# A deep-and-cross recommender kernel: the logit kept as a column across partitions, and stored from there

### What is the reference?

```python
x0 = jnp.concatenate([u, it, num_vec, cat_vec], axis=-1)     # (1024, 2624)
x = x0
for i in range(4):
    x = x0 * (x @ Wc[i] + bc[i]) + x                         # Wc[i] (2624, 2624)
h = jax.nn.relu(x0 @ W0 + b0)                                # W0 (2624, 1024)
for i in range(3):
    h = jax.nn.relu(h @ Wh[i] + bh[i])                       # Wh[i] (1024, 1024)
return jax.nn.sigmoid(jnp.concatenate([x, h], axis=-1) @ Wf + bf)   # (1024, 1)
```

### What does the change do?

`part` gets a ninth column and is cleared at the start. The last chunk to be summed (3) writes its sum into column 8; columns 0 to 7 are reduced before it into `others`. The sigmoid then takes column 8 as input and `others` as bias, on 128 partitions, and the store writes one value from each partition. All six small matmuls' call sites of the row form go, at L3's tile 6 and at the end.

```diff
--- before.py
+++ after.py
@@ -182,7 +182,7 @@
 BANK_AFTER = {"Mb": 1, "H1b": 5, "H2a": 6}
 LOGIT_OUT = {("N3", 7): [6], ("L3", 2): [7], ("L3", 11): [0], ("L3", 12): [1], ("L3", 13): [4]}
 LOGIT_AT_END = [5, 2, 3]
-DENSE_LOGIT = ("L3", 6)
+LOGIT_LAST = 3
 FW_HEADS = {("NM", 1): ("N0", 0, 6), ("L0", 1): ("NM", 0, 2), ("N3", 5): ("N3", 2, 4), ("N3", 6): ("N3", 0, 2)}
 FW_RESTS = {("NM", 2): ("N0", 0, 6), ("L0", 1): ("NM", 0, 2), ("N3", 5): ("N3", 2, 4), ("N3", 6): ("N3", 0, 2)}
 FW_NO = {"N0": [1, 2, 3, 4, 5, 6], "NM": [7, 8], "N3": [11, 12, 9, 10, 13, 14]}
@@ -269,7 +269,7 @@
         marks, sel = part_of("marks"), sb("sel", [P, N_HB, P], f32r)
         idx, idx_ok = part_of("idx").bitcast(i32), sb("idx_ok", [P, NF], i32)
         idx_c, idx_f = part_of("idx_c").rearrange("p (k n) -> p k n", k=3), sb("idx_f", [P, 3, NF])
-        part, total, res = sb("part", [P, 8]), sb("total", [P, 1]), sb("res", [1, P])
+        part, others, res = sb("part", [P, 9]), sb("others", [P, 1]), sb("res", [P, 1])
         one, warm = sb("one", [1, 1]), sb("warm", [1, 1])
         ps = ctx.enter_context(nc.psum_tensor("ps", [P, 8, BANK], f32))
 
@@ -293,8 +293,8 @@
         s_fw_hi, s_fw = sem("s_fw_hi"), sem("s_fw")
         s_x, s_x_kept, s_relu = sem("s_x"), sem("s_x_kept"), sem("s_relu")
         s_y_sum, s_y, s_y_kept = sem("s_y_sum"), sem("s_y"), sem("s_y_kept")
-        s_part, s_total, s_logit, s_res, s_stored = sem("s_part"), sem("s_total"), sem("s_logit"), sem("s_res"), sem("s_stored")
-        s_chain = sem("s_chain")
+        s_part, s_others, s_res, s_stored = sem("s_part"), sem("s_others"), sem("s_res"), sem("s_stored")
+        s_chain, s_zero = sem("s_chain"), sem("s_zero")
         block = ctx.enter_context(nc.Block())
 
         def slot(buf, i, a, b, where=slice(0, P)):
@@ -341,7 +341,7 @@
                     src = stream[AT_STREAM[i] + P * a:AT_STREAM[i] + P * b].rearrange("(p c) -> p c", p=P)
                     sp.dma_start(slot(raw, i, a, b), src).then_inc(loaded(i, a)[0], 16)
             sp.wait_ge(s_res, 1)
-            sp.dma_start(out.rearrange("p c -> c p"), res[:]).then_inc(s_stored, 16)
+            sp.dma_start(out, res[:]).then_inc(s_stored, 16)
             sp.wait_ge(s_stored, 16)
 
         @block.gpsimd
@@ -449,8 +449,9 @@
                     act.wait_ge(*loaded(i, a))
                     nc.scalar.copy(slot(w_hi, i, a, b), slot(raw, i, a, b)).then_inc(s_hi, 1)
 
-            act.wait_ge(s_logit, 1)
-            nc.scalar.activation(res[:], ps[0:1, TURN_BANK, 0:P], ACT.Sigmoid).then_inc(s_res, 1)
+            act.wait_ge(s_others, 1)
+            act.wait_ge(s_part, 8)
+            nc.scalar.activation(res[:], part[:, 8:9], ACT.Sigmoid, bias=others[:]).then_inc(s_res, 1)
 
         @block.vector
         def _(dve):
@@ -506,10 +507,13 @@
                 if c == 0:
                     dve.wait_ge(s_x, 3 * N_CROSS)
                 dve.wait_ge(s_pe, chunk_done("L3", c))
+                k = 8 if c == LOGIT_LAST else c
                 nc.vector.scalar_tensor_tensor(x[:, a:b], ps[:, c, 0:b - a], 1.0, x[:, a:b],
-                                               ALU.mult, ALU.mult, accum_out=part[:, c:c + 1]).then_inc(s_part, 1)
+                                               ALU.mult, ALU.mult, accum_out=part[:, k:k + 1]).then_inc(s_part, 1)
 
             nc.vector.memset(one[:], 1.0).then_inc(s_one, 1)
+            nc.vector.memset(part[:], 0.0).then_inc(s_zero, 1)
+            dve.wait_ge(s_zero, 1)
             dve.wait_ge(s_small, 16)
             size, top, base = (idx_c[:, k] for k in range(3))
             n, wrap, at_row = (idx_f[:, k] for k in range(3))
@@ -565,9 +569,10 @@
                                             ALU.subtract).then_inc(s_lo, 1)
 
             for c in LOGIT_AT_END:
+                if c == LOGIT_LAST:
+                    dve.wait_ge(s_part, 7)
+                    nc.vector.tensor_reduce(others[:], part[:, 0:8], mybir.AxisListType.X, ALU.add).then_inc(s_others, 1)
                 cross_logit(c)
-            dve.wait_ge(s_part, 8)
-            nc.vector.tensor_reduce(total[:], part[:, 0:N_CROSS], mybir.AxisListType.X, ALU.add).then_inc(s_total, 1)
 
         @block.tensor
         def _(pe):
@@ -692,10 +697,6 @@
                                          start=True, stop=True).then_inc(s_num_mm, 1)
                 for kind, q in TURNS.get(at, []):
                     transposes(kind, q)
-                if at == DENSE_LOGIT:
-                    pe.wait_ge(s_part, 2)
-                    for k in (N_CROSS, N_CROSS + 1):
-                        nc.tensor.matmul(ps[0:1, TURN_BANK, 0:P], part[:, k:k + 1], ident, start=(k == N_CROSS), stop=False)
                 if at in SPREAD_PE:
                     c = SPREAD_PE[at]
                     pe.wait_ge(s_relu, RELU_NO["H0b"])
@@ -817,9 +818,6 @@
                             product(i, c, lo, pos, heads, off)
                 rest_products(i)
 
-            pe.wait_ge(s_total, 1)
-            nc.tensor.matmul(ps[0:1, TURN_BANK, 0:P], total[:], ident, start=False, stop=True).then_inc(s_logit, 1)
-
 
 def kernel(**inputs):
     import numpy as np
```

### Where does the old version spend its time?

One profiled execution on the slowest core, in us unless ns is written; L12 is line 12 of the kernel. 1 busy time (PEld: TensorE's weight loads), 2 busy tenths in 40 slices (PEclk: granted clock), 3 DMA queues, 4 the chain that ended last, 5 costly groups with the idle time before them and its releaser, 6 DMA issues.

```text
span 414.1 us, 4579 instructions; the slowest of 8 cores (412.7 to 414.1 us)
## 1 busy us (share of the span) xinstructions
PE 380.1 (92%) x1806; PEld 321.7 (78%) x1806; DVE 331.6 (80%) x254; ACT 275.1 (66%) x240; POOL 53.3 (13%) x37
## 2 busy tenths in 40 slices
PE   0769589999989999999998999999999998899997
PEld 0547279987969998997886998989987766587886
DVE  2568778777797986888979698688778998798896
ACT  3566665655657675758866575875967885667774
POOL 3888860000000001001110000200000000000000
PEclk9998779999999999999998999999999999999999
DMA  8999999999999999999999999999999999999990
GB/s 227 314 335 333 329 327 348 342 346 335 334 344 330 348 350 337 344 348 333 322 330 346 346 348 337 347 345 337 346 319 341 337 348 327 342 344 345 344 305 26
DMA packets 18430, 135.45 MB, mean 327 GB/s; under 512 B 2421, under 2 KB 2822, under 8 KB 5990
## 3 DMA queue, kind: packets, MB, share of 16 engines
q1 hardware_dynamic: 17486, 134.19, 95.9%
q0 software_dynamic: 896, 0.92, 1.0%
q10 hardware_dynamic: 28, 0.05, 0.0%
HBM read 135.03 MB, written 0.13 MB: 326 GB/s over the span
## 4 chain that ended last, share of the span: by engine, by line
PE 56%; DMA 28%; DVE 8%; ACT 6%; issue 1%; SPq 0%; ACTq 0%; DVEq 0%
PE ps L643 53%; DMA raw<-stream 28%; DVE w_lo L564 6%; ACT w_hi L450 5%; PE ps L594 1%; DVE xT_hi L481 1%; DVE x L492 1%; PE ps L601 1%; ACT xT_hi L388 1%; ACT wfh L397 0%; PE ps L705 0%; PE ps L765 0%; PE ps L698 0%; PE ps L615 0%; DVE x L509 0%
## 5 line engine op out<-in xcount | busy, mean ns | idle before, releaser
L564 DVE TENSOR_TENSOR w_lo<-raw,w_hi 128x2624 fp32r<-128x2624 f32 (+11 forms) x163 | 291.8, 1828 | 70.2 <-ACT w_hi L450 67.4
L450 ACT CAST w_hi<-raw 128x2624 fp32r<-128x2624 f32 (+11 forms) x163 | 243.8, 1530 | 95.0 <-DMA raw<-stream 92.9
L643 PE MATMUL ps<-w_hi,xT_hi 128*128 128x438 f32 (+3 forms) x252 | 60.4, 374 | 1.1 <-ACT w_hi L450 1.1
L643 PE MATMUL ps<-w_lo,xT_hi 128*128 128x438 f32 (+3 forms) x252 | 58.4, 365 | 1.4 <-DVE w_lo L564 1.4
L643 PE MATMUL ps<-w_hi,x0T_hi 128*128 128x512 f32 (+4 forms) x194 | 57.2, 372 | 0.9 <-ACT w_hi L450 0.9
L643 PE MATMUL ps<-w_hi,xT_lo 128*128 128x438 f32 (+3 forms) x252 | 58.0, 364 | 0.0
L643 PE MATMUL ps<-w_hi,x0T_lo 128*128 128x512 f32 (+4 forms) x194 | 56.3, 367 | 0.0
L643 PE MATMUL ps<-w_lo,x0T_hi 128*128 128x512 f32 (+4 forms) x194 | 50.3, 371 | 1.7 <-DVE w_lo L564 1.7
L643 PEld LDWEIGHTS ps<-w_lo,xT_hi 128*128 128x128 f32 (+1 forms) x252 | 45.7, 188 | 6.2 <-DVE w_lo L564 3.6
L643 PEld LDWEIGHTS ps<-w_hi,xT_hi 128*128 128x128 f32 (+1 forms) x252 | 45.6, 192 | 6.1 <-issue 2.1
L643 PEld LDWEIGHTS ps<-w_hi,xT_lo 128*128 128x128 f32 (+1 forms) x252 | 47.0, 191 | 2.8
(11 more groups left out here) (73 smaller groups left out, 170.7 us busy)
## 6 DMA issues: line engine op xcount, KB each, us to landing
raw<-stream SPq DMA_DIRECT2D x60, 1312.0 KB
raw<-stream SPq DMA_DIRECT2D x27, 1024.0 KB
raw<-stream SPq DMA_DIRECT2D x6, 1313.0 KB
raw<-stream SPq DMA_DIRECT2D x4, 1280.0 KB
raw<-stream SPq DMA_DIRECT2D x8, 512.0 KB, 16.2
raw<-stream SPq DMA_DIRECT2D x3, 656.0 KB
raw<-stream SPq DMA_DIRECT2D x2, 867.0 KB
raw<-stream SPq DMA_DIRECT2D x4, 352.0 KB, 14.7
```

Of the source, the lines that this page charges most:

```text
L450: nc.scalar.copy(slot(w_hi, i, a, b), slot(raw, i, a, b)).then_inc(s_hi, 1)
L564: nc.vector.tensor_tensor(slot(w_lo, i, a, b), slot(raw, i, a, b), slot(w_hi, i, a, b), ALU.subtract).then_inc(s_lo, 1)
L643: return nc.tensor.matmul(ps[:, ph.bank0 + c, 0:n], st[where, pos, :], moving[where, a:a + n], start=start, stop=stop, skip_group_check=ph ...
```

### How long did it take before?

| | |
|---|---|
| median of three runs | 423.98 us (415.24 to 424.75) |
| the profiled execution | 416.57 us, span 414.1 us on its slowest core |
| spans of all cores | 412.7 to 414.1 us |
| TensorE busy | 380.1 us, 92% |
| VectorE busy | 331.6 us, 80% |
| ScalarE busy | 275.1 us, 66% |
| DMA, mean | 327 GB/s, 135.45 MB |
| the chain that ended last | PE 56%, DMA 28%, DVE 8%, ACT 6%, issue 1% |

### What happened to the run time?

The kernel now needs 2.4% more time.

The changed kernel took 425.51 us (median of six runs, 423.57 to 434.02). The kernel before, run beside it, took 419.68 us (median of six, 414.35 to 425.16). The ratio uses the undisturbed runs of each kernel alone (three of the kernel before, 414.35 to 415.37 us, and five of the changed one, 423.57 to 425.67 us) and so says more than the two medians: it is 1.0236, with a 95% interval of 1.0216 to 1.0257, slower by 2.4% or about 10 us. The prediction was 416.3 us and a range that ended at 424.2.

What follows compares the result with a forecast made beforehand. It took the end as one serial chain behind a weight stream hardly touched. Chain -0.65, early turn -0.1, store +0.5 made about -0.25 us or nothing visible: from 416.57 to 416.3 us, range 413.8 to 424.2 us.

Steps and rivals of the forecast that it cites:

- the price of the store: Final store at the kernel's end: 128 pieces of 4 bytes, eight packets of about 74 ns per engine, 0.5 us dearer.
- The strongest way to slower: Final store: all 128 pieces go through one DMA engine in turn, 9.5 us, time 425.5 us; held unlikely, slower 0.04.
- The chance of 0.04: Whole kernel: the chance given to slower, beside 0.93 for within 2% and 0.03 for faster.
- The range: Whole kernel's time: 413.8 to 424.2 us, set by the spread of the runs before (415.24 to 424.75), not the change.
- The chain before the store: Kernel's end: reduce and turning matmuls leave the serial chain, so the sigmoid starts near 411.7 instead of 412.34, 0.65 us less.
- the reduce of the other columns: Before the last sum: its 0.16 us fits in VectorE's 0.56 us of idling, so it costs nothing.
- the early turning matmuls: TensorE at 381 us: removing 0.60 us of work mostly lengthens a later wait for VectorE; gain counted as 0.1 us.
- The wait that it read: At 404.06 us: TensorE had caught up with VectorE and waited, so most of the early turn's gain would go there.

### Why was the prediction wrong?

**The main cause: the store.** One store of 128 adjacent pieces of 4 bytes took 6.6 to 13.3 us from its issue to the core's end, where the one piece of 512 bytes before took 1.5 us. With this store alone put into the kernel before, the ratio to it was 1.0251 (1.0217 to 1.0285). With a one-piece store put back into the changed kernel it was 0.9986 (0.9970 to 1.0002). The whole change stood at 1.0236.

**The step that failed: the price of the store.** The prediction gave the 128 pieces 0.5 us more than the one piece; the runs showed 5 to 12 us more. It took the price from the gathers, which look up the table rows at the start: 74 ns for each packet on a DMA engine. The count was right: 144 packets appear, 128 pieces and 16 more, and all had moved 1.1 us after the issue. The packet price was too high, as these held an engine for about 8.7 ns each, where the gathers' were 1 KB in the mean (0.92 MB in 896). But engine time is not what a store at the end of a program waits for. It waits for its completion signal, and on core 5 the DMA engines were idle for 11.8 us between the last packet and the landing. The gathers could not show this cost: they write 256-byte rows to the core's own memory (SBUF), not 4-byte neighbours to HBM. The Trainium skill describes this wait in "DMA: Bandwidth & Descriptors", under "Anatomy of one DMA", there for a DMA issued by GpSimd: the semaphore waits for the write receipt, which "can cause a surprisingly long delay especially when the write target is HBM". The trace agrees for this store of SyncE, with a landing 12.9 us after the issue.

**What makes it slow.** In one execution with eight stores in a row, 128 adjacent pieces of 4 B took 14.3 us on core 0 and 7.0 us on core 1; 128 pieces of 4 B set 512 B apart took 1.40 and 1.44 us, 128 of 64 B 1.40 and 1.43 us, and 128 of 512 B 1.54 and 1.55 us. So size and number matter only together with neighbourhood. That 4-byte writes into the same short stretch of memory are worked off one after another fits the difference between these forms, and by it each write takes an estimated (7.0 - 1.4) / 128, about 44 ns. How short the stretch must be is not shown: at steps of 64 B the pieces were quick. That each of them is a read, a change and a write back of a larger unit would fit too, but no run here shows it directly. The same page of the Trainium skill says, under Specifications, that transfers below 512 bytes make the DMA engine read, modify and write. A threshold of 512 bytes by itself does not tell the slow from the quick here, since the pieces of 64 B were as quick as those of 512 B; the measurement decides.

**Why some cores need twice as long.** The time is that of the slowest of eight cores, and in every profiled execution with the new store one or more of them needed 11.8 to 15.3 us. In the profile of the changed kernel core 4 ended at 415.1 us and core 5 at 422.3, core 1 at 415.5 and core 0 at 422.2: the second of the pair ends some 7 us after the first, as if its 128 writes stood behind the other's. In the run with eight stores a single 512-byte piece of core 1 took 7.24 us while core 0's small writes went on, and on three more pairs it was the same (6.4 to 6.6 us, where the other core took 1.1 us). The page "HBM Reference" of the Trainium skill, under Specifications (TRN2), states that pairs of cores share an HBM domain. The waits here went by the pairs 0 and 1, 2 and 3, 4 and 5, 6 and 7; that the shared memory is where they meet is not shown. Other pairs of the changed kernel's profile (2 and 3, 6 and 7) took 6.6 to 7.4 us on both cores, and with the new store alone in the kernel before, cores 0 and 1 took 15.0 and 13.4 us, 4 and 5 13.6 and 14.4 us. So a pair may have one long store, two or none. What decides it stays open.

**The strongest way to slower named nearly the right time by luck.** It put all 128 pieces on one DMA engine, 9.5 us and 425.5 us (its terms add up to 425.3). By the 8.7 ns that a piece held an engine, one engine would have needed 1.1 us. The measured 425.51 us comes from pieces that were spread over several engines, and whose completion was then waited for with the engines idle. The chance of 0.04 was drawn from the engines' spread, and so said nothing of that wait. The range had the same fault: its top of 424.2 us came from the scatter of the runs before.

**The rest of the sum.** The chain before the store got shorter by 0.6 us, for which the prediction had 0.65, and the reduce of the other columns was hidden. For the early turning matmuls it counted a gain of 0.1 us out of 0.6, because TensorE waited for VectorE later on. With them put back beside a one-piece store the ratio was 0.9985, without them 0.9986, each to about 0.0017, so a gain of 0.1 us fits and was not resolved. The wait that it read was of 0.16 us and of a weight load, with no gap in the matmuls, which by itself could not have shown that the rest hides there.

### What carries over to other kernels?

Price a final store by where its bytes land, and not by how long they hold a DMA engine. A column of one 4-byte value per partition becomes 128 neighbouring writes, which here cost 5 to 12 us more than one contiguous piece of the same 512 bytes. Two turning matmuls, 0.38 us, were a cheap way to avoid them. Where a column has to be stored, pieces of 64 bytes or values 64 bytes apart took 1.4 us, as long as the other core of the pair had no neighbouring small writes under way. And when a metric is the slowest of several cores, a cost that doubles on some of them counts doubled.

### What was not expected of the hardware?

A store can be held up by the neighbouring core's small writes: one contiguous piece of 512 B took 1.09 us on core 0 and 7.24 us on core 1, which went on at about the time at which core 0's own were finished. DMA engine activity showed none of it: 144 packets moved within 0.3 us, and the landing came 12.9 us after the issue. And a single profile misled on the compute side, where the start of the sigmoid lay 2.8 us earlier in the mean than before, while the ratio of the change with a one-piece store gave 0.6 us (between 1.3 us gained and 0.1 us lost).
